# Routing of a mixture-of-experts stage in batches of 1, 1, 2, 4, 4, 4 sequences ahead of the shared expert

## The edit

Routing no longer follows the shared expert one sequence at a time. The logits of a batch of sequences (sizes 1, 1, 2, 4, 4, 4) are collected in one PSUM bank, and softmax, top two, placing and gates run once for the whole batch, while the shared expert works on the sequences of the batch before. Statistics go in groups of 1, 3, 4, 4, 4 with one power operation on GpSimd for each. The top two come from two maxima, each with the lowest index by a second maximum, and not from all pairs. The payload ring grows from 4 to 8 buffers, the ring of transposed inputs from 2 to 6, the loops of the stage are unrolled, and the table of blocks is computed inside the turn of sequence 12.

```diff
+NB = 4
+BT = NB * QT
-R_STEPS = 18
+R_TOP = 16
+R_STEPS = R_TOP + 6
-PAY_RING = 4
+PAY_RING = 8
+X_RING = 6
...
+        BATCH = [range(0, 1), range(1, 2), range(2, 4), range(4, 8), range(8, 12), range(12, 16)]
+        NJ = len(BATCH)
+        NORMS = [range(0, 1), range(1, 4), range(4, 8), range(8, 12), range(12, 16)]
...
+        def route_rstd_gpsimd(pool, f, g):
+            c, b = tiles_of(NORMS[g]), NORMS[g][0]
+            if f * SEQS + b > NB:
+                pool.wait_ge(fs["f_xn"], f * SEQS + b - NB)
+            pool.wait_ge(fs["f_eps"], f * NG + g + 1)
+            pool.tensor_tensor(r_rstd[b // NB % 2][:, c], r_var[b // NB % 2][:, c],
+                               half_neg[:, 0:1].to_broadcast([P, c.stop - c.start]), ALU.pow).then_inc(fs["f_rstd"], 1)
...
         def route_norm_scalar(act, f, b):
+            if f * HALVES + b // 2 >= PAY_HALVES:
+                act.wait_ge(fs[f"pay_out{b // 2 % PAY_HALVES}"], half_uses(f, b // 2))
...
+        def route_top_vector(dve, f, j):
...
+            for k in range(TOPK):
+                at, v = n + 5 + 6 * k, (score, rest)[k]
+                dve.tensor_reduce(top[:, k, c], v[:, c, :], AX.X, ALU.max).then_inc(z["r_step"], 1)
+                dve.tensor_tensor(below[:, c, :], v[:, c, :], of_tiles(top[:, k, :], bt), ALU.subtract).then_inc(z["r_step"], 1)
+                dve.scalar_tensor_tensor(out=weight[:, c, :], in0=below[:, c, :], scalar=0.0, in1=by_index,
+                                         op0=ALU.is_equal, op1=ALU.mult).then_inc(z["r_step"], 1)
+                dve.tensor_reduce(r_max[:, c], weight[:, c, :], AX.X, ALU.max).then_inc(z["r_step"], 1)
+                dve.tensor_tensor(pick[:, k, c, :], weight[:, c, :], of_tiles(r_max, bt),
+                                  ALU.is_equal).then_inc(z["r_step"], 1)
+                if k == 0:
+                    dve.scalar_tensor_tensor(out=rest[:, c, :], in0=pick[:, 0, c, :], scalar=-4.0, in1=score[:, c, :],
+                                             op0=ALU.mult, op1=ALU.add).then_inc(z["r_step"], 1)
...
+        def scatter_gpsimd(pool, f, b):
+            z, j, slot = fs, BATCH_OF[b], b % PAY_RING
+            pool.wait_ge(z["pos_done"], f * NJ + j + 1)
+            pool.wait_ge(z["f_cp"], f * SEQS + b + 1)
...
         def ffn_tensor(pe, f, ph):
+            route_turn_tensor(pe, f, 0)
+            logits_tensor(pe, f, 0)
+            place_tensor(pe, f, 0)
+            for j in range(1, NJ + 1):
+                left = []
+                for i, b in enumerate(BATCH[j - 1]):
+                    rows = front_of(j, i)
+                    for r in left:
+                        logits_tensor(pe, f, r)
+                    left = rows
+                    for r in rows[0:1]:
+                        route_turn_tensor(pe, f, r)
+                    for k in range(FC):
+                        shared_gate_tensor(pe, f, b, k)
+                    for k in range(FC):
+                        shared_up_tensor(pe, f, b, k)
+                    for r in rows[1:2]:
+                        route_turn_tensor(pe, f, r)
+                        logits_tensor(pe, f, rows[0])
+                        left = rows[1:2]
+                    if j < NJ and i == top_turn(j) and len(BATCH[j - 1]) < NB:
+                        for r in left:
+                            logits_tensor(pe, f, r)
+                        left = []
+                    if j < NJ and b == BATCH[j - 1][-1] and len(BATCH[j - 1]) == NB:
+                        place_tensor(pe, f, j)
+                    if b:
+                        shared_down_tensor(pe, f, b - 1)
+                    if j < NJ and b == BATCH[j - 1][-1] and len(BATCH[j - 1]) < NB:
+                        place_tensor(pe, f, j)
             shared_down_tensor(pe, f, SEQS - 1)
             moe_tensor(pe, f)
...
+                    if j == NJ and i == 0:
+                        table_vector(dve, f)
             shared_add_vector(dve, f, SEQS - 1)
...
-            for b in range(3):
-                route_rstd_gpsimd(pool, f, b, b % 2)
-            route_pairs(pool, batch)
+            for g in range(2):
+                route_rstd_gpsimd(pool, f, g)
+            for b in range(SEQS):
+                scatter_gpsimd(pool, f, b)
+                if b in RSTD_AFTER:
+                    route_rstd_gpsimd(pool, f, RSTD_AFTER[b])
             moe_gpsimd(pool, f)
```

More of the change, by code:

```diff
@@ L171, in program @@
         silu_g = sb("silu_g", [P, FC, L])
[L172 to L208, removed]
         stack.close()
@@ L239, in program @@
         x_dt = sb("x_dt", [P, QT, DI])
+        stack = ExitStack()
+        hid_h = [sb(f"hid_h{i}", [P, L], F32R) for i in range(FC)]
+        hid_l = [sb(f"hid_l{i}", [P, L], F32R) for i in range(FC)]
+        r_stats = sb("r_stats", [P, BT, 6])
+        r_mv = [sb(f"r_mv{i}", [P, BT, 2]) for i in range(2)]
+        r_var = [sb(f"r_var{i}", [P, BT]) for i in range(2)]
+        r_rstd = [sb(f"r_rstd{i}", [P, BT]) for i in range(2)]
+        r_shift = [sb(f"r_shift{i}", [P, BT]) for i in range(2)]
+        r_max = sb("r_max", [P, BT])
+        r_log = sb("r_log", [P, BT, E])
+        r_exp = sb("r_exp", [P, BT, E])
+        r_sum = sb("r_sum", [P, BT])
+        r_one = sb("r_one", [P, BT])
+        score = sb("score", [P, BT, E])
+        rest = sb("rest", [P, BT, E])
+        below = sb("below", [P, BT, E])
+        weight = sb("weight", [P, BT, E])
+        top = sb("top", [P, TOPK, BT])
+        chosen = sb("chosen", [P, BT, E], BF16)
+        pick = sb("pick", [P, TOPK, BT, E])
+        picked = sb("picked", [P, TOPK, BT, E])
+        pos = sb("pos", [P, BT, E])
+        pos_f = sb("pos_f", [P, TOPK, BT])
+        pos_i = sb("pos_i", [P, TOPK, SEQS * QT], I32)
+        first = sb("first", [P, E])
+        i_blk = sb("i_blk", [P, 2], I32)
+        i_exp = sb("i_exp", [P, E], I32)
+        iota_f = sb("iota_f", [P, 2])
+        ecap = sb("ecap", [P, E])
+        eoff = sb("eoff", [P, E])
+        run = sb("run", [P, E])
+        run_i = sb("run_i", [P, E], I32)
+        t_cnt = sb("t_cnt", [P, E])
+        t_nb = sb("t_nb", [P, E])
+        t_sq = sb("t_sq", [P, E, E])
+        t_start = sb("t_start", [P, E])
+        t_end = sb("t_end", [P, E])
+        t_oh = sb("t_oh", [P, 2, E])
+        t_past = sb("t_past", [P, 2, E])
+        t_row = sb("t_row", [P, 2, E])
+        t_exp = sb("t_exp", [P, 2, E])
+        t_val = sb("t_val", [P, 2, 2])
+        t_int = sb("t_int", [P, 2, 2], I32)
+        stack.close()
+        stack = w_stack
         wx_h = sb("wx_h", [P, TAPS, XB * P], F32R)
@@ L248, in program @@
         y_w = sb("y_w", [P, DI // P])
+        stack = ExitStack()
+        hid = sb("hid", [P, FC, L])
+        rh = [sb(f"rh{i}", [P, L], F32R) for i in range(X_RING)]
+        rl = [sb(f"rl{i}", [P, L], F32R) for i in range(X_RING)]
+        stack.close()
+        stack = w_stack
         stack = ExitStack()
@@ L300, in program @@
               + [f"xb_in{j}" for j in range(RING)] + [f"y_out{j}" for j in range(Y_RING)]
-              + [f"pay_out{j}" for j in range(PAY_RING)] + [f"y2_in{j}" for j in range(Y2_RING)]}
+              + [f"pay_out{j}" for j in range(PAY_HALVES)] + [f"y2_in{j}" for j in range(Y2_RING)]}
         block = ctx.enter_context(nc.Block())
@@ L818, in route_stats_vector @@
[L818 to L841, removed]
@@ L903, in route_b_vector, with route_copy_scalar @@
-        def route_b_vector(dve, f, b):
-            z = fs
-            n = (f * SEQS + b) * R_STEPS
-            dve.wait_ge(z["r_exped"], f * SEQS + b + 1)
-            dve.tensor_reduce(r_sum[:, :], r_exp[:, :, :], AX.X, ALU.add).then_inc(z["r_step"], 1)
+                                      bias=r_shift[j % 2][:, at:at + 1], scale=r_rstd[j % 2][:, at:at + 1])
+            last.then_inc(fs["f_xn"], 1)
+        def route_copy_scalar(act, f, b):
+            slot = b % PAY_RING
+            act.wait_ge(fs["f_xn"], f * SEQS + b + 1)
+            act.activation(pay[slot][:, :, 1, 0:D], pay[slot][:, :, 0, 0:D], ACT.Copy).then_inc(fs["f_cp"], 1)
@@ new lines, in route_lo_vector, with logits_tensor @@
+        def route_lo_vector(dve, f, b):
+            dve.wait_ge(fs["f_hi"], f * SEQS + b + 1)
+            dve.tensor_tensor(rl[b % X_RING][:, :], ln_bank[:, :], rh[b % X_RING][:, :],
+                              ALU.subtract).then_inc(fs["f_lo"], 1)
+            dve.tensor_copy(pay[b % PAY_RING][:, :, :, D:D + 1].bitcast(I32),
+                            idall[:, b * QT:(b + 1) * QT, :].rearrange("p t (k o) -> p t k o", o=1))
+        def logits_tensor(pe, f, b):
+            pe.wait_ge(fs["f_lo"], f * SEQS + b + 1)
+            j = BATCH_OF[b]
+            if b == BATCH[j][0] and f * NJ + j:
+                pe.wait_ge(fs["r_step"], (f * NJ + j - 1) * R_STEPS + 2)
+            for t in range(QT):
+                c, at = slice(t * P, (t + 1) * P), ((b - BATCH[j][0]) * QT + t) * E
```

(155 more changed lines are left out.)

270 lines of the change are left out of this document (83 added, 187 removed).

## What the kernel has to compute

```python
# x is 16 sequences of 512 tokens, 128 features, float32
x = x + attention(layernorm(x))
x = x + ffn(layernorm(x))      # the stage that the change touches
x = x + ssm(layernorm(x))
x = x + ffn(layernorm(x))      # the same stage again

def ffn(x, Wr, Wg, Wu, Wd, Sg, Su, Sd):          # E = 8 experts, D = 256 hidden
    scores = softmax(xt @ Wr)
    topk_w, topk_idx = top_k(scores, 2)          # ties go to the lower index
    topk_w = topk_w / (topk_w.sum(-1, keepdims=True) + 1e-20)
    g = silu(einsum('th,ehd->etd', xt, Wg)); u = einsum('th,ehd->etd', xt, Wu)
    out_all = einsum('etd,edh->eth', g * u, Wd)
    out = sum(out_all[topk_idx, tok] * topk_w[..., None], axis=1)
    shared = silu(x @ Sg) * (x @ Su) @ Sd
    return out + shared
```

## Where the time went without the edit

| | |
|---|---|
| time, median of 3 runs | 2805.58 us (2802.05 to 2808.95) |
| the profiled execution's own time, its span | 2818.06 us, 2816.3 us |
| busy: PE, DVE, ACT, POOL | 2443.5, 1967.7, 1468.5, 1291.7 us (87%, 70%, 52%, 46%) |
| first ffn stage up to its experts | x complete at 1017.0 us, expert stage's first PE work at 1236.6 us |
| granted TensorE clock in that stage, and in the expert stage behind it | about 0.7, and 1.00 |

### Profiler output for the unedited kernel

The page is one execution under the profiler, slowest core; times in us unless marked ns, Lnnn a source line. Parts: engine busy times, 40 slices in busy tenths (PEclk is TensorE's granted clock), DMA queues, the critical chain, the costliest instruction groups (busy, mean ns, idle before and its releaser), DMA issues.

```text
span 2816.3 us, 62383 instructions
## 1 busy us (share of the span) xinstructions
PE 2443.5 (87%) x21968; PEld 1792.5 (64%) x21968; DVE 1967.7 (70%) x5809; ACT 1468.5 (52%) x2778; POOL 1291.7 (46%) x1816
## 2 busy tenths in 40 slices
PE   4999999999999979979944999999999977888991
PEld 3666556655566558868843666666667656777880
DVE  3878888788888558856665466666566667885665
ACT  1655555555555546635542456565555645654550
POOL 0445544445544437746662323333242405774661
PEclk9999999999999976779976799999889986768995
DMA  7443443344443211123331000000000000112336
GB/s 160 60 58 55 61 59 54 52 58 59 58 58 47 36 37 47 48 64 90 90 111 45 2 2 2 2 2 2 2 2 2 2 2 30 46 49 78 91 89 186
DMA packets 118421, 140.68 MB, mean 50 GB/s; under 512 B 21452, under 2 KB 79953, under 8 KB 118000
## 3 DMA queue, kind: packets, MB, share of 16 engines
q1 hardware_dynamic: 101232, 102.68, 19.6%
q0 software_dynamic: 16896, 34.12, 3.6%
HBM read 45.85 MB, written 40.54 MB: 31 GB/s over the span
## 4 chain that ended last, share of the span: by engine, by line
PE 53%; DVE 18%; issue 10%; POOL 8%; ACT 7%; DMA 1%; SPq 1%; DVEq 1%; ACTq 0%; POOLq 0%
DVE state L1796 4%; PE psum L1593 3%; POOL probs_t L562 3%; PE psum L1219 3%; POOL acc L568 3%; PE psum L476 3%; PE psum L582 2%; PE psum L1193 2%; PE psum L543 2%; PE psum L1194 2%; PE psum L1195 2%; PE psum L1641 2%; PE psum L653 2%; DVE psum L485 2%; DVE x_sb L1366 2%
## 5 line engine op out<-in xcount | busy, mean ns | idle before, releaser
L485 DVE CUSTOM_DVE_ANT_0 psum<-psum,causal 128x512 f32<-128x512 f32 (+3 forms) x1024 | 481.3, 511 | 146.6 <-PE psum L476 143.2
L553 ACT ACTIVATE probs_t<-psum 128x512 f32<-128x512 f32 (+1 forms) x768 | 388.3, 523 | 362.2 <-PE psum L543 361.4
L562 POOL TENSOR_SCALAR_AFFINE_SELECT probs_t<-probs_t 128x256 f32<-128x256 f32 x512 | 189.7, 406 | 459.0 <-ACT probs_t L553 459.0
L1328 POOL DMA_INDIRECT y_tok<-yb,xb x272 | 267.3, 983 | 177.1 <-issue 129.4
L476 PE MATMUL psum<-ls,qs 96*128 96x512 f32 (+3 forms) x1024 | 323.6, 359 | 9.9 <-DVE mx_raw L485 6.2
L543 PE MATMUL psum<-qs,ls 98*128 98x512 f32 (+3 forms) x1024 | 312.2, 349 | 3.6 <-ACT probs_t L553 1.5
L476 PEld LDWEIGHTS psum<-ls,qs 96*128 96x128 f32 x1024 | 182.0, 194 | 185.6 <-DVE mx_raw L485 88.1
L996 POOL DMA_INDIRECT x_slot<-pay,pos_i x256 | 252.0, 985 | 97.5 <-issue 74.3
L2034 POOL TENSOR_SCALAR dt_r<-dt_v 128x128 f32<-128x128 f32 x16 | 9.2, 578 | 431.1 <-DVE dt_v L1717 431.1
L543 PEld LDWEIGHTS psum<-qs,ls 98*128 98x128 f32 x1024 | 177.8, 192 | 45.0 <-ACT probs_t L553 26.9
L1292 DVE TENSOR_TENSOR bh<-psum,bs 128x512 f32<-128x512 f32 x136 | 94.0, 691 | 138.8 <-ACT bs L1254 132.7
(11 more groups left out here) (336 smaller groups left out, 6836.0 us busy)
## 6 DMA issues: line engine op xcount, KB each, us to landing
qs<-q_h SPq DMA_DIRECT2D x96, 256.0 KB, 5.4
xb<-x_slot SPq DMA_DIRECT2D x272, 66.0 KB
y<-y_tok SPq DMA_DIRECT2D x32, 512.0 KB, 3.5
qs<-q_l SPq DMA_DIRECT2D x48, 256.0 KB, 5.7
qs<-r_h SPq DMA_DIRECT2D x32, 256.0 KB, 5.5
y_tok<-yb,xb POOLq DMA_INDIRECT x272
x_sb<-in_x SPq DMA_DIRECT2D x16, 256.0 KB, 5.4
qs<-r_l SPq DMA_DIRECT2D x16, 256.0 KB, 5.7
```

Source lines behind the costliest of these rows:

```text
L485: last = dve.tensor_tensor_reduce(out=bank[n % 3][:, at:at + w_q], in0=bank[n % 3][:, at:at + w_q], in1=causal[:, L - w_q:L], scale=1.0, s ...
L553: act.activation(probs_t[:, i % 2, h % HG, UNIT_AT[k]:UNIT_AT[k] + UNIT_COLS[k]], bank[3 + m % 2][:, 0:UNIT_COLS[k]], ACT.Exp).then_inc(s[ ...
L562: last = pool.affine_select(out=p[:, :, at:at + P], in_=p[:, :, at:at + P], compare_op=ALU.is_ge, fill=0.0, base=0, pattern=[[0, 2], [1, P ...
L1328: pool.indirect_dma_start(out=y_tok[f][:, :], out_offset=bass.IndirectOffsetOnAxis(ap=xb[:, j2, k, D:D + 1].bitcast(I32), axis=0), in_=yb[ ...
```

## On the chip

Slower: a run takes 1.4% more time than it did.

The changed kernel takes 2842.33 us (median of 6 runs, 2836.13 to 2849.47) against 2803.81 us for the kernel before, measured again beside it: ratio 1.0135, 95% interval 1.0113 to 1.0156. It is slower by 38.5 us, where 38 us faster were forecast.

What follows compares the result with a forecast made beforehand. GpSimd's scatters were taken to bound each stage; 14 us of power operations plus 3 of waits plus 4 of table, less 2 of prologue, gave 19 us a stage, 38 for both: 2768 us, range 2746 to 2795.

Steps and rivals of the forecast that it cites:

- no longer waits for each sequence's choice: TensorE in the changed stage: work nearly the same, but without the wait for each sequence's choice of experts; no size given.
- The clock that was to rise a little from 0.70: TensorE's clock in the changed stage: expected a little above 0.70, as in the dense expert stage with 1.00.
- Scatters bound the stage at about 10.1 us a sequence: GpSimd in each stage: its eight scatters a sequence set the pace at about 10.1 us, where one sequence took 11.7 us.
- The term of 14 us for the power operations: GpSimd's order: 11 of a stage's 16 power operations, 1.05 us each plus gap, go, saving some 14 us a stage.
- I expect half to stay: GpSimd's waits for row numbers, 6.6 us in twelve sequences: half stay as batches deliver late, saving 3 us a stage.
- The table: End of each stage: table computed four sequences earlier, only the scatters' landing stays ahead of loading sorted rows, saving about 4 us.
- The prologue: Start of each stage: the prologue gets longer, costing 2 us a stage in the sum.
- starvation of about 10 us ahead of the first batches of two and four: GpSimd starves, TensorE keeps 0.70 and 11.7 us a sequence: stages grow about 8 us, 2822 us; slower by over 0.3%: 0.05.

## Looking back

### Why the prediction was wrong

The forecast was 2768 us (2746 to 2795), against 2805.6 us; measured were 2842.3, 1.35 per cent above the kernel before and not 1.35 per cent below it.

**The main cause.** The change made the choice of experts in the first turns a stop for TensorE. The kernel before issues the matmuls that count tokens per expert (with the row numbers made from them, they are called placing below) behind the gate and up matmuls of the same sequence, so that softmax, ranking and choice on VectorE run under 12 large matmuls. The change puts them, for its batches of 1, 1 and 2 and the first batch of 4, right behind the logits or at the end of the turn that completes them, and puts the shift that the next normalization needs behind the choice as well. From the first scatter on, TensorE stood for 5.2, 6.7 and 7.7 us at three choices and, behind the last two, for 6.0 and 3.4 us at the transposes of the next sequence. So row numbers and the inputs of the power operations reached GpSimd late, and the first six sequences took 110 and 107 us from first scatter to the seventh's in place of 70. With placing moved one turn later and the shifts moved ahead of the choice, the batches left as they are, the kernel took 2815.3 us (ratio to the kernel before 1.0033, 1.0010 to 1.0056, for 1.0135). That is 28 of the 38 us. Moving placing alone gave 2840.9 us: TensorE's wait for the choices fell from 19.7 to 1.9 us and that at the transposes rose from 12.4 to 24.7. Moving the shifts alone, a turn forward, gave 2842.1 us: the wait at the transposes fell to 3.1 us, that for the choices stayed at 19.7, and the shift had a wait of its own. The shifts alone at the place that they have in the faster kernel were not run, so how the 28 us divide between the two moves is not shown.

**Step by step.** The failed step is that TensorE "no longer waits for each sequence's choice". Where the kernel before waited 6.6 us for twelve choices, the changed one waited 19.7 us for three. It waited for 4.9 us at each of the last two batches of four as well, although they are placed a turn behind their choice; GpSimd had no gap there, so those waits cost nothing. The clock that was to rise a little from 0.70 was 0.68 in the first six sequences of the first stage, as it was in the kernel before, and 0.73 behind them. The trace of before couldn't show this wait; the order in which the changed TensorE function issues logits, down and placing did, and it wasn't followed through turn by turn.

"Scatters bound the stage at about 10.1 us a sequence" held for the last ten sequences of each stage only: 102.7 us for 115 to 116, a gain of 12.5 to 13 us.

The term of 14 us for the power operations was mis-sized. Eleven of sixteen went, but the operation's time grows with its columns: 1.04 us for 4, 2.26 for 12, 2.93 for 16. Five of them take 12.1 us where sixteen took 16.8, so 4.7 us and eleven gaps of 0.3 us were saved, some 8 us.

The term "I expect half to stay" for the row numbers, 3 us won, was wrong in sign. Waiting for them took 18.1 us in the first six sequences, and 22.8 us more went by in front of power operations with missing input, which the sum did not have at all. That last wait was not the cause: issuing the last power operation two sequences later left the time at 2851.0 us, and with placing alone moved the wait fell to 1.7 us with GpSimd's own order unchanged, while that for row numbers rose from 18.1 to 33.2 us and the kernel took 2840.9 us.

The table was right: 4 us forecast; the stretch from the last scatter to the first expert result fell by 4.5 and 3.6 us. The prologue was forecast 2 us longer and is 2.2 and 3.3 us shorter. That the ten sequences, the table and the prologue together gained 19 to 20 us a stage, just the forecast's sum, is coincidence, as the terms are others.

The forecast named starvation of about 10 us ahead of the first batches of two and four as the way to a slower kernel, and 2822 us for it. Those waits came, 7.4 and 10.8 us, but it put them down to TensorE keeping its pace of 11.7 us a sequence. The pace itself broke: 18 us a sequence in these turns. The growing batches weren't needed for it: with batches of at most two the kernel took 2839.4 us, and with batches of one, where turn after turn held such a stop of 6.2 us, 2973.7 us.

**What stays open.** With both moves the first six sequences still take 90 to 95 us for 70, and GpSimd still waits for row numbers for 19 us from 1031 to 1141 us; that remainder uses up the gains of the other stretches. About half of it is work: TensorE was busy for 74.47 us of the first 91, against 64.19 us of 70 in the kernel before. With batches it runs ahead of the scatters: in these stretches it made the logits of 11 sequences (132 small matmuls, 36.8 us) and in the kernel before those of six (72, 17.9 us). The other half is idle time, 16.5 us for 5.8. With batches of one, placing a turn later won only half of what the later turns had grown and nothing in the first six. No run took these remainders apart.

### What to carry to other kernels

When a batched step is moved ahead of other work, read each engine's new issue order turn by turn and ask what TensorE has queued between the last producer of the step's input and the first consumer of its output; if there is nothing, the whole small-operation chain on the other engines is paid in full, and it is paid first in the short batches at the start. The Trainium skill, "Perfetto Trace Analysis", section "Optimization Strategies", says that where the matmul engine sits idle waiting for others, the engines that block the critical path are to be optimized "to keep the matmul engine going". Here that was the right end to look from: GpSimd is the tighter engine and stood 22.8 us at power operations, but moving one of these won nothing, and two moves in the order of TensorE and VectorE took 8 us from TensorE's idle time in the first six sequences' 110 us and brought the kernel from 2842.3 to 2815.3 us.

Two waits that lie one behind the other on nearly the same path hide each other: an edit that removes one and wins nothing does not clear it. The trace tells, if it is asked what the engine waits for at the next instruction after the edit.

### What was not expected of the hardware

GpSimd's power operation costs 1.04, 2.26 and 2.93 us for 4, 12 and 16 columns on 128 partitions, thus about 0.16 us a column over some 0.4 us (worked out from the first and the last, which differ by 1.89 us and 12 columns). Joining small operations of this kind saves only the fixed part. VectorE's small operations behave otherwise: the reduction over eight scores took 0.19 us for 32 elements and 0.29 us for 128, so one for four sequences costs well under half of four.
